# Inner high triples in one line of rows over five tiles, moved by 17 moves, with the constant in a column of both tiles of moments and the low sums early

## The chip, the cores and the metric

One core of one Trainium2 chip. The time is the device time of one execution in microseconds. Engines are named as in the profile: PE is TensorE (PEld its weight loads), DVE VectorE, ACT ScalarE, POOL GpSimd, SP SyncE (SPq its DMA issues).

## The reference

Two layers of a compressed interaction network over 512 rows of 26 fields with 32 values each, in float32, with weights of 128 x 26 x 26 and 128 x 128 x 26:

```python
def _cin_layer(x_prev, x0, W, b):
    return jnp.einsum('bik,bjk,hij->bhk', x_prev, x0, W) + b[None, :, None]

x1 = _cin_layer(inputs, inputs, W1, b1)
x2 = _cin_layer(x1, inputs, W2, b2)
return jnp.sum(jnp.concatenate([x1, x2], axis=1), axis=-1)      # (512, 256)
```

So the first 128 outputs of a row are sums over pairs of fields of `sum_k x_i x_j`, and the last 128 are sums over triples of `sum_k x_i x_j x_l`. The kernel computes the moments of pairs and triples of fields of each row, and multiplies them by coefficients made from the weights.

## The kernel before

The 26 fields are halves of 13, each split in NA = 7 and NB = 6 fields. The pairs within one half are AA = 28, BB = 21 and AB = 42 products, LL = 91 in all. There are two tiles of moments: a low one, the 91 pair products of the low half against all 26 fields and ones, and a high one (105 rows: pairs of the high half, a row of ones, and 13 fields alone).

**Blocks.** The batch is done in 8 blocks of 64 rows. For a block, DVE makes `prods` (`products`, lines 385 to 397), SP loads the fields placed on diagonals (`x_diag`), PE multiplies the two (`fill`, line 493), and ACT copies each PSUM bank to `moments` (`keep`, line 596). Blocks 0 to 3 make chunk 0 and blocks 4 to 7 make chunk 1, 256 rows each.

**Coefficients.** Between blocks 1 and 2, PE multiplies the weights of both layers for each of 26 fields, and ACT copies the result to `d[:, j, :]`, one j at a time (line 612, `kept` counts them). After blocks 2 and 3, `d` is folded: the coefficients of a triple, which stand under several orders of its fields, are added to `s` (`fold`, line 225 or 227; `fold_rect`, 235; `own`, 241, which adds the own product and waits for the folds by the semaphore `folded`). DVE folds the low and high slots and POOL those of `inner`. Then PE transposes `s` (line 542, 4 slots a bank, 32 slots in all), ACT copies `coef_hi` (618) and DVE makes the remainder `coef_lo` (467). Each float32 value is so split in two float32r parts. DVE does block 4's products between the sums and the first `coef_lo`, and block 4's first fill reuses the bank of the first transposes, so that it waits for `coef_lo_ready`.

**Moves.** Triples within one half have coefficients in several slots, and moments are brought to where they are used by DMAs from SBUF to SBUF: `move_high` (line 251) and `move_low` (255) add rows to the tiles of moments, `move_inner` (264, six DMAs) fills the tile `inner`, `move_cross` (270 and 273, eleven DMAs) the cross products of the first layer. For chunk 0 POOL issues all of these in this order. For chunk 1 SP issues high, low and inner, and POOL cross.

**Second layer.** For each chunk, slots 0 to 12 (high), 13 to 25 (low) and 26 to 31 (inner) are taken in 13 batches. ACT makes the high part of a batch's values (`split`, line 637; at batch 10, the first of `inner`, it waits until all moves of `move_inner` have landed), DVE the low part (479), PE three matmuls for each slot (566, 567, 568). ACT is kept at most five batches ahead by `value_used`. For chunk 1 PE does batches 0 to 9, then `first_part` (553, it waits for `move_cross`), then batches 10 to 12. Then ACT adds the bias (659) and SP stores.

Of the kernel before, what the change touches and what calls it, by code (L numbers as in the profile page):

```python
# [28 lines left out]
CONST = AA + BB  # L29
# [20 lines left out]
INNER = 6  # L50
BC = BB + 1
# [3 lines left out]
ROWS = [HIGH_K] * HALF + [LOW_K] * HALF + [128] * 2 + [4 * AA - 2 * (AA - BC)] * (INNER - 2)  # L55
assert ROWS[-1] == 100

# [15 lines left out]
TURNS = SLOTS // 4  # L73
# [12 lines left out]
def pieces_before(t):  # L86
# [8 lines left out]
           (26, 28), (28, 30), (30, 32)]  # L95
# [6 lines left out]
def build(nc, x_ext, x_cols, diag_first, w_pairs, w1_t, w2_t, b2, eye, out_t):  # L102
    with ExitStack() as ctx:
# [113 lines left out]
        def fold(engine, at, slots, pieces, j0, x_at, slot_step, field_step, base):  # L217

            s0, s1 = slots
            for row, n, p, q in pieces:  # L220
                dims = [[slot_step, s1 - s0], [DW + field_step, n]]
                out = s[:, s0:s1, at + row:at + row + n]
# [7 lines left out]
        def fold_rect(at, slots, j0, x_at, slot_step, field_step):  # L230
            s0, s1 = slots
            out = s[:, s0:s1, at:at + AB].rearrange("p s (a b) -> p s a b", b=NB)
            one = w(j0 + NA, x_at, [[slot_step, s1 - s0], [field_step, NA], [DW, NB]])
            two = w(j0, x_at + NA * field_step, [[slot_step, s1 - s0], [DW, NA], [field_step, NB]])
            return nc.vector.tensor_tensor(out, one, two, ALU.add)  # L235

        def own(engine, at, slots, base):
            s0, s1 = slots
            n = base.shape[2]
            out = s[:, s0:s1, at:at + n]  # L240
            return engine.tensor_tensor(out, out, base, ALU.add)  # L241

        x0, low_y, high_at = LL, AB_AT, LL + CROSS
        high_y = high_at + CONST + 1
        in_a = d[:, HALF + NA:M, high_at:high_at + AA]
        in_b = d[:, HALF:HALF + 6, high_at + AA:high_at + CONST]
        in_last = d[:, HALF + 6:HALF + 7, high_at + AA:high_at + CONST]

# [76 lines left out]
        def _(pool):  # L325
# [8 lines left out]
            nc.gpsimd.memset(s[:, S_LOW:S_INNER, LL:LOW_MOVED], 0.0).then_inc(placed, 1)  # L334
            nc.gpsimd.memset(s[:, S_LOW:S_INNER, LOW_K:], 0.0).then_inc(placed, 1)
            nc.gpsimd.memset(s[:, S_INNER + 1, 100 + BC:], 0.0).then_inc(placed, 1)
            nc.gpsimd.memset(s[:, S_INNER + 2:, 100:], 0.0).then_inc(placed, 1)
            pool.wait_ge(kept, C_FILL + M)
            high = LL + CROSS
            nc.gpsimd.tensor_copy(s[:, S_LOW:S_LOW + NA, LOW_MOVED:LOW_K], d[:, 0:NA, 0:AA]).then_inc(placed, 1)  # L340
            nc.gpsimd.tensor_copy(s[:, NA:HALF, HIGH_MOVED:HIGH_K], d[:, NA:HALF, AA:AB_AT]).then_inc(placed, 1)
            nc.gpsimd.tensor_copy(s[:, 0:HALF, CONST:CONST + 1],
                                  d[:, 0:HALF, high + CONST:high + CONST + 1]).then_inc(placed, 1)
            nc.gpsimd.tensor_copy(s[:, S_INNER:, 0:BC],
                                  d[:, HALF + NA:M, high + AA:high + AA + BC]).then_inc(placed, 1)
            nc.gpsimd.tensor_copy(s[:, S_INNER:, BC + BB:2 * BC],
                                  d[:, HALF:HALF + 6, high + CONST:high + CONST + 1]).then_inc(placed, 1)
            nc.gpsimd.tensor_copy(s[:, S_INNER:, 2 * BC + AA:100],
                                  d[:, HALF:HALF + 6, high:high + AA]).then_inc(placed, 1)
            nc.gpsimd.tensor_copy(s[:, S_INNER, 100:], d[:, HALF + 6, high:high + AA]).then_inc(placed, 1)  # L350
            nc.gpsimd.tensor_copy(s[:, S_INNER + 1, 100 + BB:100 + BC],
                                  d[:, HALF + 6, high + CONST:high + CONST + 1]).then_inc(placed, 1)


            fold(nc.gpsimd, 2 * BC, (S_INNER, SLOTS), A_PIECES, HALF, high_y, 1, NB, in_a)
            fold(nc.gpsimd, BC, (S_INNER, SLOTS), B_PIECES, HALF + NA, high_y, NB, 1, in_b)
            fold(nc.gpsimd, 100, (S_INNER + 1, S_INNER + 2), B_PIECES, HALF + NA, high_y + 6 * NB, NB, 1, in_last
                 ).then_inc(inner_folded, 1)
            pool.wait_ge(inner_folded, 1)
            own(nc.gpsimd, 2 * BC + NA, (S_INNER, SLOTS), in_a[:, :, NA:])  # L360
            own(nc.gpsimd, BC + NB, (S_INNER, SLOTS), in_b[:, :, NB:])
            own(nc.gpsimd, 100 + NB, (S_INNER + 1, S_INNER + 2), in_last[:, :, NB:]).then_inc(inner_ready, 1)
# [9 lines left out]
        PLACED = 14  # L372

        @block.vector
        def _(dve):
            def products(t, g0, g1):
# [25 lines left out]
            for p in prods:  # L402
                nc.vector.memset(p[:, :, LL + CONST:LL + CONST + 1], 1.0).then_inc(ones_set, 1)
# [37 lines left out]
            fold(nc.vector, 0, low_t, A_PIECES, 0, x0, 1, HALF, base)  # L441
            fold(nc.vector, AA, low_t, B_PIECES, NA, x0 + NA * HALF, 1, HALF, base[:, :, AA:])
            fold_rect(AB_AT, low_t, 0, x0, 1, HALF)
            in_low = d[:, NA:HALF, 0:AA]
            fold(nc.vector, LOW_MOVED, (S_LOW + NA, S_INNER), A_PIECES, 0, low_y, 1, NB, in_low)
            in_high = d[:, 0:NA, AA:AB_AT]
            fold(nc.vector, HIGH_MOVED, (0, NA), B_PIECES, NA, low_y, NB, 1, in_high).then_inc(folded, 1)

            base2 = d[:, 0:HALF, high_at:high_at + HH]
            fold(nc.vector, 0, high_t, A_PIECES, HALF, x0, HALF, 1, base2)  # L450
            fold(nc.vector, AA, high_t, B_PIECES, HALF + NA, x0 + NA, HALF, 1, base2[:, :, AA:])
            fold_rect(CONST + 1, high_t, HALF, x0, HALF, 1).then_inc(folded, 1)

            dve.wait_ge(folded, 1)
            own(nc.vector, NA, low_t, base[:, :, NA:AA])
            own(nc.vector, AA + NB, low_t, base[:, :, AA + NB:])
            own(nc.vector, LOW_MOVED + NA, (S_LOW + NA, S_INNER), in_low[:, :, NA:])
            own(nc.vector, HIGH_MOVED + NB, (0, NA), in_high[:, :, NB:])
            dve.wait_ge(folded, 2)
            own(nc.vector, NA, high_t, base2[:, :, NA:AA])  # L460
            own(nc.vector, AA + NB, high_t, base2[:, :, AA + NB:CONST])
            own(nc.vector, CONST + 1, high_t, base2[:, :, CONST + 1:]).then_inc(sums_ready, 1)

            block_products(4)
            for m in range(TURNS):
                dve.wait_ge(kept, TURN_FILL + m + 1)
                nc.vector.tensor_tensor(coef_lo(4 * m, 4 * m + 4),  # L467
                                        bank(TURN_FILL + m).rearrange("p (s h) -> p s h", h=H),
                                        coef_hi[:, 4 * m:4 * m + 4, :].bitcast(F32), ALU.subtract
                                        ).then_inc(coef_lo_ready, 1)  # L470
# [13 lines left out]
        def _(pe):  # L484
# [52 lines left out]
            for m in range(TURNS):  # L537
# [3 lines left out]
                for i in range(4):  # L541
                    last = nc.tensor.transpose(bank(TURN_FILL + m)[:, i * H:(i + 1) * H], s[:, 4 * m + i, :],
                                               ident[:, :])
# [38 lines left out]
        def _(act):  # L582
# [3 lines left out]
            nc.scalar.activation(warm[:, :], prods[1][:, 0, LL + CONST:LL + CONST + 1], ACT.Copy)  # L586
# [29 lines left out]
            for m in range(TURNS):  # L616
                act.wait_ge(filled, TURN_FILL + m + 1)
                nc.scalar.activation(coef_hi[:, 4 * m:4 * m + 4, :],
                                     bank(TURN_FILL + m).rearrange("p (s h) -> p s h", h=H), ACT.Copy
                                     ).then_inc(kept, 1)  # L620
# [130 lines left out]
```

## Time and profile before

| | us |
|---|---|
| median of 2 runs (102.3 to 102.44) | 102.37 |
| the profiled execution | 102.65 |
| its span, first to last instruction | 100.8 |
| PE busy (granted clock 1.00 throughout) | 95.6 |
| DVE busy | 76.4 |
| ACT busy | 71.8 |
| POOL busy | 28.4 |

Busy time is a share of the span of the profiled execution; DMA issues on SP are not counted as busy. The time of an execution holds 1.85 us outside the span.

### The profile page before, as it was taken

What the parts mean: (1) busy time and instruction counts of PE and PEld (TensorE: products, weight loads), DVE (VectorE), ACT (ScalarE), POOL (GpSimd) and SP (SyncE); (2) the same over time, 40 slices, a digit from 0 to 9 for tenths busy, and PEclk for the clock granted to TensorE, in tenths of its full rate; (3) what the DMA queues carried; (4) which work ended last, traced back from release to release, by engine and by line L of the source; (5) the groups of instructions that cost most, each with busy time, mean ns of one, the idle gap of its engine ahead of it and who ended that gap; (6) DMA issues with size and microseconds to landing.
All of it is one profiled execution on the core that took longest, in us unless ns stands there. A gap on an engine that the chain in (4) does not pass through costs nothing.

```text
span 100.8 us, 2231 instructions
## 1 busy us (share of the span) xinstructions
PE 95.6 (95%) x844; PEld 94.6 (94%) x844; DVE 76.4 (76%) x199; ACT 71.8 (71%) x137; POOL 28.4 (28%) x72
## 2 busy tenths in 40 slices
PE   5999999999999999967999999999999999999990
PEld 5999999999999999866999999999999999999980
DVE  0898967899926999999999999401588978997400
ACT  4127799999997677659667767769989679885211
POOL 7200000110006999269992000000069600000000
PEclk9999999999999999999999999999999999999999
DMA  2999994260000005159597653000019786200011
GB/s 70 300 289 395 401 300 116 52 156 0 3 6 0 0 10 130 71 129 181 108 191 164 108 133 81 10 6 0 0 48 150 120 136 166 85 0 0 0 52 52
DMA packets 6170, 10.64 MB, mean 106 GB/s; under 512 B 1652, under 2 KB 4374, under 8 KB 6062
## 3 DMA queue, kind: packets, MB, share of 16 engines
q1 hardware_dynamic: 4384, 8.17, 30.1%
q0 software_dynamic: 1056, 1.67, 9.0%
q10 hardware_dynamic: 720, 0.66, 2.5%
q8 instruction: 6, 0.10, 0.5%
q14 instruction: 4, 0.03, 0.1%
HBM read 6.98 MB, written 0.52 MB: 74 GB/s over the span
## 4 chain that ended last, share of the span: by engine, by line
PE 61%; ACT 18%; DVE 16%; issue 1%
PE ps L493 32%; ACT d L612 11%; PE ps L567 8%; PE ps L568 8%; PE ps L566 8%; DVE s L227 5%; PE ps L487 4%; ACT moments L596 3%; ACT w_hi L608 3%; DVE s L241 3%; PE ps L553 3%; DVE s L235 2%; DVE prods L397 2%; DVE s L225 1%; DVE prods L389 1%
## 5 line engine op out<-in xcount | busy, mean ns | idle before, releaser
L493 PE MATMUL ps<-x_diag,prods 128*92 128x108 f32 (+1 forms) x512 | 49.9, 259 | 0.7 <-DVE coef_lo_a L467 0.7
L493 PEld LDWEIGHTS ps<-x_diag,prods 128*92 128x92 f32 (+1 forms) x512 | 49.5, 166 | 1.0 <-DVE prods L397 0.9
L596 ACT ACTIVATE moments<-ps 105x432 f32<-105x432 f32 x64 | 33.6, 529 | 16.1 <-PE ps L493 16.1
L479 DVE TENSOR_TENSOR value_lo<-moments,value_hi 126x768 fp32r<-126x768 f32 (+3 forms) x20 | 16.2, 848 | 8.2 <-ACT value_hi L637 7.8
L566 PE MATMUL ps<-value_hi,coef_hi 126*128 126x256 f32 (+3 forms) x64 | 18.5, 289 | 0.0
L567 PE MATMUL ps<-value_lo,coef_hi 126*128 126x256 f32 (+3 forms) x64 | 18.1, 283 | 0.0
L637 ACT ACTIVATE value_hi<-moments 126x768 fp32r<-126x768 f32 (+3 forms) x20 | 14.5, 758 | 1.5 <-PE ps L568 1.2
L397 DVE TENSOR_TENSOR prods<-x_ring 128x672 f32<-128x672 f32 (+1 forms) x17 | 13.7, 808 | 0.0
L567 PEld LDWEIGHTS ps<-value_lo,coef_hi 126*128 126x128 f32 (+3 forms) x64 | 12.3, 192 | 0.1
L566 PEld LDWEIGHTS ps<-value_hi,coef_hi 126*128 126x128 f32 (+3 forms) x64 | 12.3, 192 | 0.1
L389 DVE TENSOR_TENSOR prods<-x_ring 128x448 f32<-128x448 f32 (+1 forms) x17 | 10.0, 589 | 2.7 <-DMA x_ring<-x_ext 2.7
L612 ACT ACTIVATE d<-ps 128x352 f32<-128x352 f32 x26 | 11.3, 477 | 0.3
L568 PE MATMUL ps<-value_hi,coef_lo_b 120*128 120x256 f32 (+3 forms) x40 | 11.3, 283 | 0.0
L273 POOL DMA_DIRECT2D second<-moments x18 | 9.2, 517 | 0.0
L527 PE MATMUL ps<-w_hi 128*128 128x352 f32 x26 | 8.5, 328 | 0.0
L528 PE MATMUL ps<-w_lo,w_hi 128*128 128x352 f32 x26 | 8.3, 321 | 0.0
L529 PE MATMUL ps<-w_hi,w_lo 128*128 128x352 f32 x26 | 8.3, 320 | 0.0
L270 POOL DMA_DIRECT2D moments<-moments x4 | 2.4, 594 | 20.4 <-ACT moments L596 20.4
L568 PEld LDWEIGHTS ps<-value_hi,coef_lo_b 120*128 120x128 f32 (+3 forms) x40 | 7.7, 192 | 0.0
L391 DVE TENSOR_TENSOR prods<-x_ring 128x288 f32<-128x288 f32 (+1 forms) x17 | 7.4, 433 | 0.0
L568 PE MATMUL ps<-value_hi,coef_lo_a 126*128 126x256 f32 x24 | 6.8, 283 | 0.0
L227 DVE TENSOR_TENSOR s<-d 128x13 f32<-128x13 f32 (+16 forms) x33 | 5.9, 245 | 0.0
(62 smaller groups left out, 106.2 us busy)
## 6 DMA issues: line engine op xcount, KB each, us to landing
x_ring<-x_ext SPq DMA_DIRECT2D x7, 288.0 KB, 4.0
x_diag<-x_cols SPq DMA_DIRECT2D x24, 54.0 KB, 2.0
w_raw<-w_t SPq DMA_DIRECT2D x1, 896.0 KB, 8.3
w_raw<-w_t SPq DMA_DIRECT2D x1, 768.0 KB, 6.6
out_t<-res SPq DMA_DIRECT2D x4, 128.0 KB, 1.7
x_diag<-diag_first ACTq DMA_DIRECT2D x1, 432.0 KB, 4.2
u_raw<-w_t SPq DMA_DIRECT2D x1, 384.0 KB, 8.2
moments<-moments POOLq DMA_DIRECT2D x1, 364.0 KB, 7.5
```

What stands on the lines that cost most here:

```text
L227: last = engine.tensor_tensor(out, one, w(j0 + p, x_at + q * field_step, dims), ALU.add)
L273: queue.dma_start(second[c][HALF * i:HALF * (i + 1), :], alone[:, MC + 4 + i, :]).then_inc(moved_cross[c], 16)
L389: nc.vector.tensor_tensor(pairs(0, LL, [[NA, 4], [1, NA]]), fields(0, [[XH, 2], [0, 4], [1, NA]]), fields(0, [[XH, 2], [1, 4], [1, NA]]), ...
L397: nc.vector.tensor_tensor(pairs(AB_AT, LL + 1, [[NB, NA], [1, NB]]), fields(0, [[XH, 2], [1, NA], [0, NB]]), fields(XB, [[XH, 2], [0, NA], ...
L479: nc.vector.tensor_tensor(value_lo[v % RING][0:rows, 0:n, :], values(c, u0, u1), value_hi[v % RING][0:rows, 0:n, :].bitcast(F32), ALU.subtract
L493: last = nc.tensor.matmul(bank(n)[0:rows, g * WIDTH:(g + 1) * WIDTH], prods[slot][:, q * PER_BANK + g, columns], x_diag[slot][:, :, q * PE ...
L566: nc.tensor.matmul(out, coef_hi[0:rows, u, :], hi, start=u == 0, stop=False)
L567: nc.tensor.matmul(out, coef_hi[0:rows, u, :], lo, start=False, stop=False)
L568: last = nc.tensor.matmul(out, coef_lo(u, u + 1)[0:rows, 0, :], hi, start=False, stop=u == SLOTS - 1)
L596: nc.scalar.activation(moments[t // 4][0:rows, MC * half:MC * (half + 1), b0:b0 + NB_BANK], bank(n)[0:rows, 0:PER_BANK * WIDTH].rearrange( ...
L612: nc.scalar.activation(d[:, j, :], bank(C_FILL + j)[:, 0:DW], ACT.Copy).then_inc(kept, 1)
L637: nc.scalar.activation(value_hi[v % RING][0:rows, 0:n, :], values(c, u0, u1), ACT.Copy).then_inc(value_hi_ready, 1)
```

## The change

The triples inside the high half are 13 groups ("thirds") of up to AA + BB = 49 rows. Before, they were packed by hand in six slots of `inner` of 128, 128 and four times 100 rows, by six moves of up to six slots each. Now the 13 groups stand one behind the other, 13 x 49 = 637 rows, cut at each 128 rows into five slots of 128, 128, 128, 128 and 125 rows. Each group is a move of its own, and the four groups that cross a border are two moves, so that there are 17 moves of 8 to 49 rows with 1 KB each. Slots go from 32 to 31, and the last batch has one slot. The eighth bank of transposes holds three.

The column of ones now stands at LL, between the low and the high products, and belongs to both tiles of moments (before, the low tile had a row there that its coefficients multiplied by 0). `products` writes the high half one column further on, and the weights' columns are placed accordingly. `s` has fewer places to clear, and POOL counts 10 instead of 14 steps in `placed`.

On DVE, the folds for the rows that `move_low` and `move_high` add (`low_aa`, `low_bb`) now come first and wait only for the first 13 copies of `d`. Their `own` additions follow at once, behind a wait for `folded`. Two `own` additions of the high slots have become one. On POOL, three copies wait for 13 copies of `d` too, and the inner folds are two groups (6 slots of A, 7 slots of B) instead of three.

```diff
-INNER = 6
-BC = BB + 1
+INNER = 5
+AABB = AA + BB
...
-ROWS = [HIGH_K] * HALF + [LOW_K] * HALF + [128] * 2 + [4 * AA - 2 * (AA - BC)] * (INNER - 2)
+INNER_ROWS = AABB * HALF
+ROWS = [HIGH_K] * HALF + [LOW_K] * HALF + [128] * (INNER - 1) + [INNER_ROWS - 128 * (INNER - 1)]
...
-           (26, 28), (28, 30), (30, 32)]
+           (26, 28), (28, 30), (30, 31)]
...
-        INNER_MOVES = [(0, 0, AA, BC, 7, 6), (BC, 0, AA, BC, 0, 6), (2 * BC, 0, 0, AA, 7, 6),
-                       (2 * BC + AA, 0, 0, AA, 0, 6), (100, 0, 0, AA, 6, 1), (100, 1, AA, AA, 6, 1)]
+        INNER_MOVES = []
+        for third in range(HALF):
+            at, end = AABB * third, AABB * (third + 1)
+            while at < end:
+                stop = min(end, (at // 128 + 1) * 128)
+                INNER_MOVES.append((third, at - AABB * third, at, stop - at))
+                at = stop
...
-            for row, slot, r0, n, s0, count in INNER_MOVES:
-                queue.dma_start(inner[c][row:row + n, slot:slot + count, :],
-                                moments[c][r0:r0 + n, high + s0:high + s0 + count, :]).then_inc(moved_inner[c], 16)
+            for third, row, at, n in INNER_MOVES:
+                queue.dma_start(inner[c][at % 128:at % 128 + n, at // 128, :],
+                                moments[c][1 + row:1 + row + n, high + third, :]).then_inc(moved_inner[c], 16)
...
+            dve.wait_ge(w2_lo_ready, len(W2_PARTS))
+            dve.wait_ge(kept, C_FILL + HALF)
+            fold(nc.vector, (S_LOW + NA) * H + LOW_MOVED, H, A_PIECES, 0, low_y, 1, NB, low_aa)
+            fold(nc.vector, HIGH_MOVED, H, B_PIECES, NA, low_y, NB, 1, low_bb).then_inc(folded, 1)
+            dve.wait_ge(folded, 1)
+            own(nc.vector, (S_LOW + NA) * H + LOW_MOVED, H, low_aa, NA)
+            own(nc.vector, HIGH_MOVED, H, low_bb, NB)
             dve.wait_ge(kept, C_FILL + M)
```

On DVE, behind blocks 2 and 3's products and ahead of the sums (`s` takes the sums, `d` the coefficients), there stood before:

```order
L434 TENSOR_TENSOR u_t<-u_raw 128x384 [waits small_loaded]
L435 TENSOR_SCALAR b_k<-b_raw 128x1
L225 TENSOR_TENSOR s<-d 128x13x7 [waits kept]
L227 TENSOR_TENSOR s<-d 128x13x6
L227 TENSOR_TENSOR s<-d 128x13
```

At the same place stands now the first of the small folds; its wait for `kept` is for 13 copies.

```order
L442 TENSOR_TENSOR u_t<-u_raw 128x384 [waits small_loaded]
L443 TENSOR_SCALAR b_k<-b_raw 128x1
L235 TENSOR_TENSOR s<-d 128x6x7 [waits kept,w2_lo_ready]
L237 TENSOR_TENSOR s<-d 128x6x6
L237 TENSOR_TENSOR s<-d 128x6
```

And where they end, before the large folds with their wait for all 26 copies:

```order
L237 TENSOR_TENSOR s<-d 128x7x2
L237 TENSOR_TENSOR s<-d 128x7x3
L250 TENSOR_TENSOR s<-s,d 128x6x21 [waits folded]
L250 TENSOR_TENSOR s<-s,d 128x7x15
L235 TENSOR_TENSOR s<-d 128x13x7 [waits kept]
L237 TENSOR_TENSOR s<-d 128x13x6
```

The thirteen folds of six and seven slots and two additions have moved ahead of the sums of 13 slots.

On SP, after the blocks (rows x elements; 256 elements are 1 KB), the moves of chunk 1 were:

```order
L251 DMA moments<-moments 21x3328 [waits kept]
L255 DMA moments<-moments 28x3328
L264 DMA inner<-moments 22x1536 x2
L264 DMA inner<-moments 28x1536 x2
L264 DMA inner<-moments 28x256 x2
L320 DMA out_t<-res 128x256 [waits res_ready] x4
```

The same place now, first the head and then the tail:

```order
L262 DMA moments<-moments 21x3328 [waits kept]
L266 DMA moments<-moments 28x3328
L281 DMA inner<-moments 49x256 x2
L281 DMA inner<-moments 30x256
L281 DMA inner<-moments 19x256
L281 DMA inner<-moments 49x256 x2
L281 DMA inner<-moments 11x256
L281 DMA inner<-moments 38x256
L281 DMA inner<-moments 49x256
L281 DMA inner<-moments 41x256
L281 DMA inner<-moments 8x256
```

```order
L281 DMA inner<-moments 49x256 x2
L281 DMA inner<-moments 22x256
L281 DMA inner<-moments 27x256
L281 DMA inner<-moments 49x256 x2
L337 DMA out_t<-res 128x256 [waits res_ready] x4
```

Between them stands nothing else; the stores of the results come behind seventeen moves instead of six.

## Rows read from the trace of the kernel before

**Rows 1.** Windows: length, busy time of each engine (instructions), clock, DMA share, GB/s.

```profile
73.00:95.00 22.00, 22.00 (x181) 21.86 (x180) 18.45 (x24) 16.81 (x27) 5.77 (x11) 1.00 0.42 81
```

**Rows 2.** Timeline, PE, 42 to 49: start, us, line, operands, count, idle before.

```profile
41.76 1.01 PE L493 MATMUL ps<-x_diag,prods 128*105 128x108 f32 x9
43.69 3.69 PE L542 MATMUL ps<-ident,s 128*128 128x128 f32 x32 [0.91 <-DVE s L241]
48.06 1.16 PE L493 MATMUL ps<-x_diag,prods 128*105 128x108 f32 x10 [0.68 <-DVE coef_lo_a L467]
```

**Rows 3.** Timeline, DVE, 24 to 50.

```profile
31.18 0.31 DVE L225 TENSOR_TENSOR s<-d 128x91 f32<-128x91 f32 x1 [2.92 <-ACT d L612]
...
34.89 0.22 DVE L225 TENSOR_TENSOR s<-d 128x42 f32<-128x42 f32 x1
...
36.80 0.31 DVE L225 TENSOR_TENSOR s<-d 128x91 f32<-128x91 f32 x1
...
40.30 3.04 DVE L241 TENSOR_TENSOR s<-s,d 128x273 f32<-128x273 f32 x7
...
47.23 1.87 DVE L467 TENSOR_TENSOR coef_lo_a<-ps,coef_hi 128x512 fp32r<-128x512 f32 x3
```

**Rows 4.** The chain that ended last, in order of time: start, us, what.

```profile
48.06 24.50 PE ps L493 x256
...
94.75 1.30 PE ps L553 x6
96.06 0.12 PE ps L566
```

**Rows 5.** Lines by form, DVE, 31 to 44: busy us, mean ns.

```profile
L241 DVE TENSOR_TENSOR s<-s,d 128x126 f32<-128x126 f32 x1 | 0.3, 277 | 0.0
...
L241 DVE TENSOR_TENSOR s<-s,d 128x105 f32<-128x105 f32 x1 | 0.3, 257 | 0.0
```

**Rows 6.** Timeline, POOL, 16 to 80.

```profile
39.00 1.92 POOL L241 TENSOR_TENSOR s<-s,d 128x126 f32<-128x126 f32 x3
...
44.83 2.98 POOL L264 DMA_DIRECT2D inner<-moments  x6
...
48.97 4.58 POOL L273 DMA_DIRECT2D second<-moments  x9
```

**Rows 7.** Timeline, SP's DMA issues, 36 to 101.

```profile
54.37 2.89 SPq L281 DMA_DIRECT2D x_diag<-x_cols  x4
```

**Rows 8.** Timeline of SP's DMA issues in windows of one issue each, 74 to 84.

```profile
74.57 0.80 SPq L255 DMA_DIRECT2D moments<-moments  x1
75.40 1.91 SPq L264 DMA_DIRECT2D inner<-moments  x1
77.36 2.00 SPq L264 DMA_DIRECT2D inner<-moments  x1
79.40 0.77 SPq L264 DMA_DIRECT2D inner<-moments  x1
80.21 1.07 SPq L264 DMA_DIRECT2D inner<-moments  x1
81.32 1.45 SPq L264 DMA_DIRECT2D inner<-moments  x1
82.82 0.76 SPq L264 DMA_DIRECT2D inner<-moments  x1
```

**Rows 9.** Timelines, ACT and DVE, 72 to 101: chunk 1's batch 10.

```profile
91.25 0.63 ACT L637 ACTIVATE value_hi<-inner 128x512 fp32r<-128x512 f32 x1 [0.51 <-PE ps L568]
...
91.92 0.69 DVE L479 TENSOR_TENSOR value_lo<-inner,value_hi 128x512 fp32r<-128x512 f32 x1 [0.20 <-ACT value_hi L637]
```

**Rows 10.** The page's DMA issues: KB each, median us to landing.

```profile
x_diag<-x_cols SPq DMA_DIRECT2D x24, 54.0 KB, 2.0
...
out_t<-res SPq DMA_DIRECT2D x4, 128.0 KB, 1.7
```

**Rows 11.** The page's DMA queues: packets, MB, share of 16 engines.

```profile
q1 hardware_dynamic: 4384, 8.17, 30.1%
```

More of the change, by code:

```diff
@@ L215, in w, with sums, fold @@
             return bass.AP(tensor=d, offset=j * DW + column, ap=[[M * DW, 128]] + dims)
-        def fold(engine, at, slots, pieces, j0, x_at, slot_step, field_step, base):
-            s0, s1 = slots
+        def sums(at, step, count, row, n):
+            return bass.AP(tensor=s, offset=at + row, ap=[[SLOTS * H, 128], [step, count], [1, n]])
+        def fold(engine, at, step, pieces, j0, x_at, third_step, field_step, base):
+            count = base.shape[1]
             for row, n, p, q in pieces:
-                dims = [[slot_step, s1 - s0], [DW + field_step, n]]
-                out = s[:, s0:s1, at + row:at + row + n]
+                dims = [[third_step, count], [DW + field_step, n]]
+                out = sums(at, step, count, row, n)
                 one = w(j0 + q, x_at + p * field_step, dims)
@@ L228, in fold, with fold_rect, own @@
             return last
-        def fold_rect(at, slots, j0, x_at, slot_step, field_step):
+        def fold_rect(at, slots, j0, x_at, third_step, field_step):
             s0, s1 = slots
             out = s[:, s0:s1, at:at + AB].rearrange("p s (a b) -> p s a b", b=NB)
-            one = w(j0 + NA, x_at, [[slot_step, s1 - s0], [field_step, NA], [DW, NB]])
-            two = w(j0, x_at + NA * field_step, [[slot_step, s1 - s0], [DW, NA], [field_step, NB]])
+            one = w(j0 + NA, x_at, [[third_step, s1 - s0], [field_step, NA], [DW, NB]])
+            two = w(j0, x_at + NA * field_step, [[third_step, s1 - s0], [DW, NA], [field_step, NB]])
             return nc.vector.tensor_tensor(out, one, two, ALU.add)
[L237 to L241, printed above, removed]
-        x0, low_y, high_at = LL, AB_AT, LL + CROSS
[L244 to L247, printed above, removed]
+        def own(engine, at, step, base, row=0):
+            out = sums(at, step, base.shape[1], row, base.shape[2] - row)
+            return engine.tensor_tensor(out, out, base[:, :, row:], ALU.add)
+        x0, low_y, high_at = LL, AB_AT, LL + CROSS
+        high_y = high_at + 1 + AABB
+        low_aa, low_bb = d[:, NA:HALF, 0:AA], d[:, 0:NA, AA:AB_AT]
+        high_aa = d[:, HALF + NA:M, high_at + 1:high_at + 1 + AA]
+        high_bb = d[:, HALF:HALF + NA, high_at + 1 + AA:high_at + 1 + AABB]
+        INNER_AA, INNER_BB = S_INNER * H + NA * AABB, S_INNER * H + AA
         def move_high(queue, c):
@@ L355, in _ @@
[L355 to L358, printed above, removed]
+            nc.gpsimd.tensor_copy(s[:, 0:HALF, 0:1], d[:, 0:HALF, high_at:high_at + 1]).then_inc(placed, 1)
+            pool.wait_ge(kept, C_FILL + M)
+            nc.gpsimd.tensor_copy(s[:, S_LOW:S_INNER, CONST:CONST + 1], d[:, HALF:M, high_at:high_at + 1]
+                                  ).then_inc(placed, 1)
@@ new lines, in _ @@
+            nc.gpsimd.tensor_copy(sums(S_INNER * H, AABB, NA, 0, AA),
+                                  d[:, HALF:HALF + NA, high_at + 1:high_at + 1 + AA]).then_inc(placed, 1)
+            nc.gpsimd.tensor_copy(sums(S_INNER * H + NA * AABB, AABB, NB, AA, BB),
+                                  d[:, HALF + NA:M, high_at + 1 + AA:high_at + 1 + AABB]).then_inc(placed, 1)
+            fold(nc.gpsimd, INNER_AA, AABB, A_PIECES, HALF, high_y, 1, NB, high_aa)
+            fold(nc.gpsimd, INNER_BB, AABB, B_PIECES, HALF + NA, high_y, NB, 1, high_bb).then_inc(inner_folded, 1)
@@ L449, in _ @@
[L449 to L457, printed above, removed]
@@ new lines, in _ @@
+            fold_rect(AB_AT, (S_LOW, S_INNER), 0, x0, 1, HALF).then_inc(folded, 1)
+            base2 = d[:, 0:HALF, high_at + 1:high_at + HH]
+            fold(nc.vector, 1, H, A_PIECES, HALF, x0, HALF, 1, base2[:, :, 0:AA])
+            fold(nc.vector, 1 + AA, H, B_PIECES, HALF + NA, x0 + NA, HALF, 1, base2[:, :, AA:AABB])
+            fold_rect(1 + AABB, (0, HALF), HALF, x0, HALF, 1).then_inc(folded, 1)
+            dve.wait_ge(folded, 2)
+            own(nc.vector, S_LOW * H, H, base[:, :, 0:AA], NA)
@@ L540, in _ @@
                 pe.wait_ge(kept, TURN_FILL + m - BANKS + 1)
-                for i in range(4):
-                    last = nc.tensor.transpose(bank(TURN_FILL + m)[:, i * H:(i + 1) * H], s[:, 4 * m + i, :],
+                for u in range(4 * m, min(4 * m + 4, SLOTS)):
+                    last = nc.tensor.transpose(bank(TURN_FILL + m)[:, u % 4 * H:(u % 4 + 1) * H], s[:, u, :],
                                                ident[:, :])
@@ L719 @@
     own = both(HALF)
-    pairs[:, :, high:high + CONST] = own[:, :, 0:CONST]
-    pairs[0, :, high + CONST] = b1
-    pairs[:, :, high + CONST + 1:] = own[:, :, CONST:]
+    pairs[0, :, high] = b1
+    pairs[:, :, high + 1:] = own
     w1_t = np.zeros((128, 2, 3, H), np.float32)
```

69 lines of the change are left out of this document (24 added, 45 removed).

## The prediction

> **What bounds the kernel now.** I read the windows of busy time first, then TensorE's own order of time, then the engines that it waits for, and last the queue that issues the moves. From 73 to 95 us TensorE is busy for the whole 22.00 us at a granted clock of 1.00 [rows 1]: there each matmul that goes is time that goes. In the middle there are two holes [rows 2]: 0.91 us before the 32 transposes at 43.69, put down to VectorE's sums, and 0.68 us before block 4's first moment matmul at 48.06, put down to VectorE's first low part of the coefficients. VectorE in turn begins its sums at 31.18 after 2.92 us without work, waiting for ScalarE's copies of `d` [rows 3]. So three places count: VectorE from 28 to 48, the matmul triples from 73 on, and whatever brings `inner` to the end of chunk 1.
>
> **The change part by part.** *One slot less.* Slots go from 32 to 31. Each slot costs three matmuls in each chunk, 0.12 us each on the chain [rows 4]: 2 x 3 x 0.12 = 0.72 us, on the path, since TensorE has no gap there [rows 1]. One transpose goes too: 3.69/32 = 0.12 us [rows 2]. The 13th batch of each chunk has one slot, so ScalarE and VectorE do less there; they are ahead of TensorE, so I count nothing.
>
> *Low sums early.* The six-slot and seven-slot folds stand from 34.89 to 36.80, 1.91 us [rows 3]. Their two additions of the own product take 0.28 and 0.26 us alone [rows 5], overlapping in the pipeline: about 0.4 together. They now wait for the 13th copy of `d` instead of the 26th, and run in the 2.92 us in which VectorE waits: 2.3 us of work fits, with 0.6 us left for the added wait for `folded`. Queued behind that wait is the whole of VectorE's line, so if it overran, the large sums would start later by the excess; I take 0, with up to 0.3 us as the bound. Two of the high sums' own additions become one, 0.07 us less or so. VectorE's sums end 2.3 us earlier, at 43.34 - 2.3 = 41.0 us.
>
> TensorE finishes block 3's moments at 43.69 - 0.91 = 42.78 us [rows 2], so it no longer waits for VectorE there, and 0.91 us go. GpSimd is the next candidate: it ended its inner sums at 40.9 us [rows 6], and it loses a third fold of six instructions and an own addition while its B fold gains a seventh slot, so it is not later than 40.9. Next, VectorE does block 4's products, 47.23 - 43.34 = 3.9 us [rows 3], from 41.0 to 44.9, and its first low part is done near 45.6. TensorE's 31 transposes end at 42.78 + 3.57 = 46.35. The second hole, 0.68 us, goes too. Both limits hold with 0.7 us to spare at least, so I count the whole: **0.91 + 0.68 + 0.12 + 0.72 = 2.43 us** of gain.
>
> *17 moves for 6, chunk 0.* These go out on GpSimd, where six took 2.98 us, 0.50 each [rows 6]. Seventeen take 8.5. Behind them in the same queue stand the eleven moves of the cross products, which ended at 48.97 + 4.58 = 53.55 and now end near 59; they are first wanted by TensorE behind block 7, at 48.06 + 24.50 [rows 4] less 1.7, or 70.9. The bound on landing is 9 us or so, so this is hidden; if a landing took 12 us it would not be.
>
> One more queue is touched: SP issues the diagonal tiles of block 6 from 54.37, which took 2.89 us for four [rows 7] while the earlier moves were in flight. Four blocks take 24.50 us [rows 4], so block 6 starts 2 x 6.1 us after 48.06, at 60.3, and no wait is seen there. Everything shifts alike, but the moves of chunk 0 now last longer beside it: 0 to 1 us, and I take 0, since the bytes are fewer.
>
> *17 moves for 6, chunk 1.* These go out on SP, and here the price is large. Six moves took from 75.40 to 83.58, 1.91, 2.00, 0.77, 1.07, 1.45 and 0.76 us [rows 8]. The size doesn't set it: a move of 28 rows of 1 KB took 1.45 and 0.76, one of six times the bytes 0.77 and 1.07. An issue costs at least 0.76 whatever it carries, and the low move, with nothing in front but the high move, took 0.80. The first two waited longer, while the high and low moves were in flight. ScalarE's split of batch 10 waits for all seventeen.
>
> When must they have landed? ScalarE began batch 10 of chunk 1 at 91.25, and VectorE ended its low part at 91.92 + 0.69 = 92.61 [rows 9], so 1.36 us lie between arrival and the matmuls. TensorE reached these after the first part of the sums, at 94.75 + 1.30 = 96.05 [rows 4]; with chunk 0 shorter by 0.36 that is 95.7. So an arrival up to 95.7 - 1.4 = **94.3 us** (in the times of before, since the start of the moves shifts along) costs nothing; each us later is a us of idle TensorE.
>
> When do they land? The first two as before, so the third begins at 79.40. Fifteen remain. At the floor, 0.76 plus a gap of 0.05, the last begins at 79.40 + 14 x 0.81 = 90.7. At the mean of the last four of before, 1.01 + 0.05, it begins at 94.2. At the mean of all six, 1.36 + 0.05, with no special first two, it begins at 75.40 + 16 x 1.41 = 98.0. I take 0.99 a piece, nearer to the last four, since the high and low moves are gone by then but the cross products are not: 79.40 + 14 x 0.99 = 93.3. From issue to landing a lightly loaded queue takes 1.7 (stores) to 2.0 us (diagonal tiles) [rows 10]; with more in flight I add 2.3. Arrival is at 95.6, **1.3 us too late**.
>
> The Trainium skill (page DMA: Bandwidth & Descriptors, section Rules for kernel authors) says to coalesce many small transfers, since below 64 KB one pays mostly overhead. The 28 KB moves of [rows 8], no cheaper to issue than 168 KB, agree with it; it speaks against cutting 637 KB into 17 pieces.
>
> **The sum.** The profiled execution took 102.65 us, its span 100.8. 102.65 - 2.43 + 1.3 = 101.5. The runs' median lies 0.28 below the profiled one, so I predict 101.2 us, 1.1% below 102.37. That is inside the 2% that a measurement of this kernel can tell from no change.
>
> **The rivals.** *The moves land in time* (A). If an issue costs under 0.90 us with its gap, 79.40 + 14 x 0.90 + 2.3 = 94.3 and nothing is lost: 102.37 - 2.43 = 99.9 us, 2.4% faster. For it: three of the seven issues lie at 0.76 to 0.80, and the transfers in flight would be smaller. Against: two of the last four were above 1.
>
> *SP is the bound of the end* (B), slower than before. If each of the seventeen costs the mean of the six, the last one begins at 98.0 and lands at 100.3, 6.0 us late: 102.37 - 2.43 + 6.0 = 105.9 us, 3.5% slower. It decides from 98.8 us on, that is, from 1.22 us an issue after the first two. For it: 1.91, 2.00 and 1.45 in six. Against: the two longest fall in the time of the high and low moves, which are the same as before and over by 82 or so.
>
> *A move with few rows of its own rides on few DMA engines* (C). The packets of SP's queue took 30.1% of 16 x 100.8 us over 4384 packets, 0.11 us each [rows 11]. A 41-row move on one DMA engine would then take 4.5 us and a 19-row one 2.1. If one engine carried a quarter of the 637 rows, about 150, that is 16.6 us from 77 on, to 93.6 at best and 97 if it is fed as the issues come: 99.9 to 102.7 us. The page just named (section Why a DMA increments its semaphore by 16 and not by 1) states such a rule: the engine count is the largest number up to 16 that divides the rows. By that rule 49 rows use seven engines, and the pieces of 19 and 41 rows use one; an estimate from it puts 151 rows on the first engine. Nothing in the rows shows which engine a packet used.
>
> *The middle does not close* (D). Were VectorE's sums not what TensorE waits for at 43.69, only 0.84 us would be gained: 102.37 - 0.84 + 1.3 = 102.8. Against it: the waits name VectorE at both holes, and GpSimd is done at 40.9.
>
> **How the numbers follow.** The forecast, late by 0.4 to 4.4 us because of the issues, has 0.47 and a range of its own from 100.3 to 104.4. A has 0.30, B 0.14, C 0.05 (between the forecast and A), D 0.04. Faster by over 2% (below 100.3) is A and a little of C: 0.32. Slower by over 2% (above 104.4) is B and a rest: 0.15. Same is 0.53. The range reaches down to A's 99.9 with 0.2 for its spread, and up to the middle of B, 104.9.
>
> **What would show it.** In the changed profile: no hole before the transposes, and the second one gone; 31 transposes; VectorE's sums ended near 41. Seventeen issues on SP that end near 94 in the times of before, some 1.7 earlier in its own, and ScalarE's batch 10 of chunk 1 waiting on `inner`, with TensorE idle for about a us after the first part. If that wait is absent, A holds; if it is over 4 us, B. I am wrong altogether if GpSimd's moves hold back block 6's tiles, or if VectorE's early folds overrun the time in which it waited.

## The result, and the profile after

| | before | changed |
|---|---|---|
| median, us | 102.39 (10 runs, 102.26 to 103.06) | 99.47 (11 runs, 99.29 to 100.62) |
| the profiled execution, us | 102.65 | 99.73 |
| its span, us | 100.8 | 97.9 |

The ratio is 0.9728, with a 95% interval of 0.9696 to 0.9761: 2.7% faster. A ratio leaves out executions over 1.5% longer than the fastest of the same kernel, save where the text says that all count. I had predicted 101.2 us, and 99.7 as the lower end of the range. What happened is rival A, and a little more.

TensorE's timeline in the changed kernel answers to [rows 2, 4]:

```profile
30.30 12.29 PE L501 MATMUL ps<-x_diag,prods 128*105 128x108 f32 x128
42.43 3.55 PE L550 MATMUL ps<-ident,s 128*128 128x128 f32 x31
45.88 24.46 PE L501 MATMUL ps<-x_diag,prods 128*105 128x108 f32 x256
```

No row ends in a bracket: both holes are gone, there are 31 transposes, and block 4 begins 2.18 us earlier. For the sum by pieces two rows of before are needed that were not shown, from the timelines of TensorE and ScalarE:

```profile
30.49 12.29 PE L493 MATMUL ps<-x_diag,prods 128*105 128x108 f32 x128
98.25 0.47 ACT L659 ACTIVATE res<-ps,b_k 128x256 f32<-128x256 f32 x1 [1.77 <-PE ps L568]
```

The last bias addition starts at 95.31 in the changed kernel (below), 2.94 us earlier. The pieces, each as the difference of two starts: 0.19 before block 3 (30.49 to 30.30), which I don't count as the change's, as in the experiments below block 3 begins anywhere between 30.04 and 30.99; 1.07 up to the transposes (13.20 to 12.13); 0.92 up to block 4 (4.37 to 3.45); 0.76 from there on (50.19 to 49.43).

VectorE's timeline answers to [rows 3]:

```profile
28.32 0.22 DVE L235 TENSOR_TENSOR s<-d 128x42 f32<-128x42 f32 x1
...
29.89 0.47 DVE L250 TENSOR_TENSOR s<-s,d 128x126 f32<-128x126 f32 x2
31.00 0.32 DVE L235 TENSOR_TENSOR s<-d 128x91 f32<-128x91 f32 x1 [0.64 <-ACT d L620]
...
38.70 2.46 DVE L250 TENSOR_TENSOR s<-s,d 128x273 f32<-128x273 f32 x4
...
45.06 1.87 DVE L477 TENSOR_TENSOR coef_lo_a<-ps,coef_hi 128x512 fp32r<-128x512 f32 x3
```

The low folds run from 28.32 to 30.36, and 0.64 us of the old wait is left. The sums end at 41.16, where I had worked out 41.0, and the low part begins at 45.06. GpSimd's moves of chunk 0, against [rows 6]:

```profile
44.64 8.66 POOL L281 DMA_DIRECT2D inner<-moments  x17
53.29 1.17 POOL L287 DMA_DIRECT2D moments<-moments  x2
54.46 4.63 POOL L290 DMA_DIRECT2D second<-moments  x9
```

The end at 59.09 is the 59 of the prediction. SP's issues of chunk 1, one a window, against [rows 8]; the rows left out lie between 0.62 and 0.79 us:

```profile
73.20 1.84 SPq L281 DMA_DIRECT2D inner<-moments  x1
75.08 1.94 SPq L281 DMA_DIRECT2D inner<-moments  x1
77.06 0.79 SPq L281 DMA_DIRECT2D inner<-moments  x1
77.90 0.62 SPq L281 DMA_DIRECT2D inner<-moments  x1
...
83.03 0.69 SPq L281 DMA_DIRECT2D inner<-moments  x1
...
87.59 0.69 SPq L281 DMA_DIRECT2D inner<-moments  x1
```

From the third issue to the last 14 steps take 10.53 us, 0.75 each with the gap. ScalarE's timeline at the end, against [rows 9], and TensorE's there:

```profile
89.72 1.48 ACT L643 ACTIVATE value_hi<-inner 128x512 fp32r<-128x512 f32 x3 [1.55 <-DMA inner<-moments]
...
95.31 0.47 ACT L665 ACTIVATE res<-ps,b_k 128x256 f32<-128x256 f32 x1 [1.41 <-PE ps L576]
```

```profile
92.02 1.03 PE L561 MATMUL ps<-moments,u_t 118*128 118x256 f32 x4
...
93.13 0.47 PE L574 MATMUL ps<-value_hi,coef_hi 128*128 128x256 f32 x1
```

ScalarE does wait for the moves, 1.55 us. But it starts 3.41 us before TensorE's batch 10 at 93.13, and 1.36 us are needed between the two [rows 9]: 2.05 us to spare. A record can begin before the work in front of it is over; by the chain of what ended last, from which the prediction took its limit, the first part ends and batch 10 begins at 92.18 + 1.30 = 93.48, and 2.40 us are to spare. That chain is now nearly all TensorE:

```profile
92.18 1.30 PE ps L561 x6
```

```profile
PE 96%; ACT 0%; issue 0%; DVE 0%
```

### The profile page after: what moved, and what is told of

The parts are those of the page before. It is cut to its first block, busy times and chain, and to the rows that moved or that the text cites. A ratio compares the mean times of both kernels' runs of the same rounds, so it can differ in the third digit from the quotient of the medians.

```text
span 97.9 us, 2228 instructions
## 1 busy us (share of the span) xinstructions
PE 94.1 (96%) x837; PEld 93.2 (95%) x837; DVE 75.6 (77%) x198; ACT 70.7 (72%) x137; POOL 34.3 (35%) x72
## 4 chain that ended last, share of the span: by engine, by line
PE 96%; ACT 0%; issue 0%; DVE 0%
PE ps L501 50%; PE ps L576 8%; PE ps L574 8%; PE ps L575 8%; PE ps L535 4%; PE ps L495 4%; PE ps L536 4%; PE ps L537 4%; PE ps L550 3%; PE ps L561 3%; ACT res L665 0%; DVE still L409 0%
## 5 line engine op out<-in xcount | busy, mean ns | idle before, releaser
L501 PEld LDWEIGHTS ps<-x_diag,prods 128*92 128x92 f32 (+1 forms) x512 | 49.0, 164 | 0.5 <-issue 0.4
L501 PE MATMUL ps<-x_diag,prods 128*92 128x108 f32 (+1 forms) x512 | 49.3, 257 | 0.1
L574 PE MATMUL ps<-value_hi,coef_hi 126*128 126x256 f32 (+3 forms) x62 | 17.9, 289 | 0.0
L575 PE MATMUL ps<-value_lo,coef_hi 126*128 126x256 f32 (+3 forms) x62 | 17.5, 283 | 0.0
L576 PE MATMUL ps<-value_hi,coef_lo_b 120*128 120x256 f32 (+3 forms) x38 | 10.7, 283 | 0.0
L281 POOL DMA_DIRECT2D inner<-moments x17 | 8.7, 519 | 0.0
```

Source lines behind the costliest of these rows:

```text
L501: last = nc.tensor.matmul(bank(n)[0:rows, g * WIDTH:(g + 1) * WIDTH], prods[slot][:, q * PER_BANK + g, columns], x_diag[slot][:, :, q * PE ...
L574: nc.tensor.matmul(out, coef_hi[0:rows, u, :], hi, start=u == 0, stop=False)
L575: nc.tensor.matmul(out, coef_hi[0:rows, u, :], lo, start=False, stop=False)
L576: last = nc.tensor.matmul(out, coef_lo(u, u + 1)[0:rows, 0, :], hi, start=False, stop=u == SLOTS - 1)
```

## The experiments

**The middle alone undone.** `late_low` is the changed kernel with the low sums waiting for all copies again:

```diff
-            dve.wait_ge(kept, C_FILL + HALF)
+            dve.wait_ge(kept, C_FILL + M)
```

> The changed kernel with one number put back: the low sums wait for all 26 copies of d, as before. Theory 1: VectorE's sums end some 2.4 us later, near 43.3, and both holes are back: 99.5 + 1.6 to 2.1 = 101.1 to 101.6 us, ratio to before 0.988 to 0.992; what is left of the gain, 0.8 to 1.2 us, is the slot. Rival (the low sums have no part in it, the rest of the change gains 2.9): 99.5 us as the changed kernel.

101.7 us, ratio 0.9887 (0.9821 to 0.9952). TensorE's timeline has both holes again:

```profile
43.57 3.58 PE L550 MATMUL ps<-ident,s 128*128 128x128 f32 x31 [0.80 <-ACT moments L604]
48.03 24.18 PE L501 MATMUL ps<-x_diag,prods 128*105 128x108 f32 x253 [0.89 <-DVE coef_lo_a L477]
```

The profile puts the first hole down to ScalarE's last copy of block 3, which ended at 43.33. The first transposes need only an older copy, though, and VectorE's sums, which they do need, ended at 43.31, as late as before: the hole is VectorE's again.

So the change without VectorE's early sums, above all one slot less, is worth 1.1% (0.5 to 1.8%), and the early sums, on top, the remaining 1.6%.

**The middle alone done.** `early_only` is the kernel before, with the two low folds and their own additions moved up as in the change (their lines at the old place go and are not shown); the slots and the six moves stay.

```diff
+            dve.wait_ge(kept, C_FILL + HALF)
+            fold(nc.vector, LOW_MOVED, (S_LOW + NA, S_INNER), A_PIECES, 0, low_y, 1, NB, in_low)
+            fold(nc.vector, HIGH_MOVED, (0, NA), B_PIECES, NA, low_y, NB, 1, in_high).then_inc(folded, 1)
+            dve.wait_ge(folded, 1)
+            own(nc.vector, LOW_MOVED + NA, (S_LOW + NA, S_INNER), in_low[:, :, NA:])
+            own(nc.vector, HIGH_MOVED + NB, (0, NA), in_high[:, :, NB:])
             dve.wait_ge(kept, C_FILL + M)
```

> The kernel before with the low sums early and nothing else (six slots of inner, six moves, 32 transposes). Theory 1: the two holes of TensorE come from VectorE's line, so both close: in the profile no idle time before the transposes at about 42.6 and none before block 4; 0.91 + 0.68 as the records show them, and up to 0.3 more because the records of neighbouring matmuls overlap where there is no hole. 102.4 - 1.6 to 1.9 = 100.5 to 100.8 us, ratio 0.982 to 0.984. Rival (the gain sits in the slot, the column of ones or the moves): under 0.8 us of gain, 101.6 or more. Rival (GpSimd becomes the bound of the middle): a hole of 0.3 us or more stays before the seventh bank of transposes.

A miss: 103.01 us, ratio 0.9989 (0.9936 to 1.0041), no gain at all. TensorE's timeline shows why:

```profile
42.40 3.66 PE L545 MATMUL ps<-ident,s 128*128 128x128 f32 x32
46.08 12.38 PE L496 MATMUL ps<-x_diag,prods 128*105 128x108 f32 x128
60.23 12.34 PE L496 MATMUL ps<-x_diag,prods 128*105 128x108 f32 x128 [1.76 <-issue]
```

Both holes closed, and a new one of 1.76 us opened before block 6. SP's and GpSimd's timelines of the same kernel:

```profile
52.40 2.75 SPq L281 DMA_DIRECT2D x_diag<-x_cols  x4
```

```profile
43.43 0.69 POOL L251 DMA_DIRECT2D moments<-moments  x1 [1.11 <-ACT moments L599]
...
44.62 2.97 POOL L264 DMA_DIRECT2D inner<-moments  x6
...
48.74 4.68 POOL L273 DMA_DIRECT2D second<-moments  x9
```

Block 6's diagonal tiles are issued 2.0 us earlier than before [rows 7] and wanted 2.0 us earlier, while GpSimd's moves, which follow chunk 0's last moments, stand only 0.2 us earlier than in [rows 6]. The tiles have closed up on the moves. "Issue" says only that the profile shows nothing that TensorE waited for; in the program a block begins when all four of its tiles have landed. How long block 6's took from issue to landing, before and here (least, median, most):

```profile
DMA to landing us min/median/max: 4.0/4.1/4.2
```

```profile
DMA to landing us min/median/max: 4.1/5.8/6.2
```

The last one lands at 60.1 here, and block 6 begins at 60.23; VectorE's products for it had been done at 58.92. So the hole is the wait for the tiles. Three experiments on this kernel ask what in the moves holds them up.

**Shorter runs, same six moves.** `early_1kb` pads each slot of chunk 0's inner tile, so that no run is over 1 KB:

```diff
-        inner = [sb("inner0", [128, INNER, CHUNK]), None]
+        inner = [sb("inner0", [128, INNER, CHUNK + 8])[:, :, 0:CHUNK], None]
```

> The kernel with only the low sums early, and a gap of 32 bytes behind each slot's row of chunk 0's inner tile, so that its six moves can't write runs over 1 KB, but are issued as six as before, with the same bytes at the same time. Theory P (length of the runs): the wait of 1.76 us before block 6 goes, ratio about 0.982. Theories Q (backlog of six quick moves) and R (cross moves): the wait stays between 1.2 and 2.2 us, ratio 0.99 to 1.00.

Ratio 1.0064 (1.0003 to 1.0125): theory P falls. In the execution that was profiled, of 107.15 us, the hole is larger still. TensorE's timeline, and the windows 58 to 62 and 64 to 66:

```profile
62.30 15.13 PE L496 MATMUL ps<-x_diag,prods 128*105 128x108 f32 x128 [3.40 <-issue]
```

```profile
58.00:62.00 4.00, 0.90 (x10) 0.71 (x8) 2.09 (x7) 1.06 (x2) 0.00 (x0) 0.92 0.77 144
64.00:66.00 2.00, 2.00 (x14) 2.00 (x13) 2.00 (x7) 1.02 (x2) 0.00 (x0) 0.50 0.00 0
```

After this hole the granted clock is 0.50, the level of 1.2 GHz, and block 6 is slow as well as late. After the 1.76 us of `early_only` it stayed at 1.00.

**The inner moves cut by slot.** `early_by_slot` issues chunk 0's inner moves as 26, of one slot each, with the same bytes:

```diff
+                moves = [(row, slot + i, r0, n, s0 + i, 1)
+                         for row, slot, r0, n, s0, count in INNER_MOVES for i in range(count)]
```

> The kernel with only the low sums early had closed both holes of the middle and lost the gain again at block 6, where TensorE waited 1.76 us for the diagonal tiles. Here, on top of that, chunk 0's six inner moves are cut by slot into 26 moves of 1 KB a row; the bytes, the slots and the sums stay the same. Theory P (the long contiguous runs of up to 6 KB hold up the tiles) and theory Q (six moves handed over within 3 us, and the cross moves right behind them, make a backlog ahead of the tiles): the 1.76-us wait goes, and the ratio to before falls to about 0.982 (100.6 to 100.9 us where before is 102.5). Theory R (it is the cross moves' traffic at the time of the tiles): GpSimd issues the cross moves later, some 10 us behind, so they fall behind block 6's tiles too, and the wait also goes here; only the next two kernels tell R from P and Q. If no theory holds and the wait stays, the ratio stays at 0.99 to 1.00.

101.35 us, ratio 0.9862 (0.9773 to 0.995); the hole is gone. The moves have 22 or 28 rows as before, so it isn't the rows of a move that made it.

**The cross moves held back.** `early_cross_late`:

```diff
+            pool.wait_ge(kept, LATE_FILL + 2 * FILLS)
             move_cross(pool, 0)
```

> The kernel with only the low sums early, where GpSimd holds back chunk 0's eleven cross moves until block 5's moments are copied, some 12 us later, so that their traffic no longer stands beside the diagonal tiles of block 6. Theory R (cross moves): the wait of 1.76 us before block 6 goes and the ratio falls to about 0.982. Theories P and Q (the inner moves themselves): the wait stays above 1.2 us, ratio 0.99 to 1.00. The cross products are wanted by TensorE only behind block 7, at about 69 us, so the delay itself should cost nothing.

101.35 us (all four executions, 100.22 to 102.75), ratio 0.9859 (0.9741 to 0.9976); gone too. So far theory R fits all three.

**The cross moves in other places of the changed kernel.** `after_cross_mid` and `after_cross_first`, of which the first is shown:

```diff
-            move_inner(pool, 0)
+            move_inner(pool, 0, 0, 6)
             move_cross(pool, 0)
+            move_inner(pool, 0, 6)
```

> The changed kernel with the same 17 and 11 moves of chunk 0, where GpSimd issues the eleven cross moves behind the sixth inner move, at 47.7 to 53.4 us, as the kernel with only the low sums early did, and the other eleven inner moves behind them. Theory R (the cross moves, issued right ahead of block 6's diagonal tiles, hold these up; 17 moves help only because the cross moves stand behind them): a hole of 1 to 2.2 us before block 6 comes back, ratio to before 0.985 to 0.995. Rival theory U (the 17 moves leave the DMA engines less loaded than the six, wherever the cross moves stand): no hole over 0.3 us, ratio 0.971 to 0.976.

> The changed kernel with chunk 0's eleven cross moves ahead of all 17 inner moves on GpSimd, at 44.6 to 50.4 us, so that inner moves are issued while block 6's diagonal tiles are. Theory R in its narrow form (cross moves in flight beside the tiles): they are issued 1.8 us before the tiles, and landed 6.5 us after their issue where they were slowest, so a part is still in flight: a hole of 0 to 1.5 us, less than with the cross moves in the middle; ratio 0.972 to 0.988. Theory U: no hole, ratio 0.971 to 0.976. A hole as large as with the cross moves in the middle would say that it is any backlog on GpSimd's queue, not the cross moves as such.

99.46 us, ratio 0.9649 (0.9579 to 0.9719), and 99.42 us, ratio 0.9669 (0.9599 to 0.9739). Their kernel before took 103.32 us there, so the times, equal to the 99.47 of the change, say more than the ratios. Neither has a hole. Theory R falls: the cross moves stood at 48.4 to 54.3 in the first one, right ahead of the tiles as in `early_only`, and held up nothing. Theory U stands. The windows from 54 to 58 us of before, `early_only` and the changed kernel (the last two numbers are DMA share and GB/s):

```profile
54.00:58.00 4.00, 4.00 (x44) 4.00 (x43) 4.00 (x14) 2.80 (x6) 0.00 (x0) 1.00 0.72 130
```

```profile
54.00:58.00 4.00, 4.00 (x45) 4.00 (x44) 3.22 (x12) 2.85 (x6) 0.00 (x0) 1.00 0.93 167
```

```profile
54.00:58.00 4.00, 4.00 (x45) 4.00 (x44) 3.72 (x12) 2.85 (x6) 4.00 (x8) 1.00 0.66 157
```

The same DMA share for all seven kernels, with block 6's four tiles (us; the last column is worked out, without a hole, as block 4's start plus half of the four blocks' time):

| | DMA share, 54 to 58 | a tile from issue to landing | the last one landed | block 6 began |
|---|---|---|---|---|
| before | 0.72 | 4.0 to 4.2 | 59.8 | 60.3 |
| `early_only` | 0.93 | 4.1 to 6.2 | 60.1 | 60.23, hole |
| `early_1kb` | 1.01 | 6.2 to 7.8 | 62.2 | 62.30, hole |
| `early_by_slot` | 0.55 | 2.5 to 3.7 | 58.1 | 58.7 |
| `early_cross_late` | 0.56 | 2.2 to 3.9 | 56.7 | 57.9 |
| changed | 0.66 | 2.7 to 3.5 | 57.3 | 58.1 |
| `after_cross_mid` | 0.54 | 2.9 to 3.5 | 58.2 | 58.8 |

The two kernels with the hole have the highest shares, 0.93 and 1.01, and the latest tiles. In both, all of chunk 0's inner and cross moves had been handed over by 54.3 us; in the four without a hole that have the early sums, a part was still to come (GpSimd issues all through the window in three, and in `early_cross_late` the cross moves follow at 58.9). Before, all had been handed over too, but block 6 was wanted 2 us later, and even so only 0.5 us was to spare. So it is how much stands ahead of the tiles, not one kind of move. That the tiles land late is measured; that the DMA engines are still at work on the moves ahead of them is my reading of the share. The Trainium skill (page DMA: Bandwidth & Descriptors, section Rules for kernel authors) advises to merge small transfers, as most of the time under 64 KB is overhead. Here the measurement decides the other way: 26 moves of 22 or 28 KB beat the six of up to 168 KB by 1.3% (ratios 0.9862 and 0.9989, whose intervals just overlap), and the hole that the six left is gone: nobody waits for these moves, and the tiles come through sooner when they and what follows them are spread in time.

**More moves for chunk 1.** `moves19` and `moves26` cut two, and all nine, of the 49-row moves of chunk 1 in two; the rows that they carry are the same.

```diff
+        CUTS = {0: 48, 1: 47, 3: 32, 4: 45, 6: 42, 8: 40, 9: 35, 11: 33, 12: 24}
...
+            if k:
+                MORE_MOVES += [(third, row, at, k), (third, row + k, at + k, n - k)]
```

> The changed kernel with two of the 49-row moves of chunk 1 cut in two (24 and 25 rows), 19 moves on SP instead of 17. In the changed kernel ScalarE waits for the last move until 89.72, TensorE wants batch 10 at 93.13 and 1.36 us lie between, so 2.05 us are to spare. Theory 1 (moves in time until the spare time is used, then one us for each us): two issues of 0.7 to 0.8 more, arrival near 91.2, nothing lost: 99.5 us, ratio 0.972. Rival (ScalarE's wait of 1.5 us costs TensorE something already): 100.5 us or more. By the prediction's own price of 0.99 an issue the arrival is near 91.7, also without loss.

100.0 us, ratio 0.973 (0.9667 to 0.9794): nothing lost that can be told from the change's 0.9728. ScalarE's batch 10 starts 0.70 us later than in the changed kernel:

```profile
90.42 1.46 ACT L653 ACTIVATE value_hi<-inner 128x512 fp32r<-128x512 f32 x3 [2.53 <-DMA inner<-moments]
```

> The changed kernel with all nine 49-row moves of chunk 1 cut in two, at a different row each (48+1, 47+2, 32+17, 45+4, 42+7, 40+9, 35+14, 33+16, 24+25), 26 moves on SP. Theory 1: nine issues more at 0.6 to 0.8 each, arrival 5.3 to 7 us later, at 95 to 96.7, so TensorE idles 3.2 to 5 us before batch 10 of chunk 1: 102.7 to 104.5 us. By the prediction's price of 0.99 an issue it would be near 106. Rival (one move's few DMA engines set the landing, not the issues): cutting the rows spreads them otherwise and the landing stays within 1 us of 89.7, 99.5 us. The issue times of the pieces also tell whether an issue costs by its rows, by their divisors, or nothing of these.

105.18 us, ratio 1.0249 (1.018 to 1.0318), more than I had expected. SP's issues, ScalarE's batch 10, TensorE's first and some later matmuls of it, and the window 98 to 100:

```profile
73.28 21.61 SPq L291 DMA_DIRECT2D inner<-moments  x26
```

```profile
96.21 1.46 ACT L653 ACTIVATE value_hi<-inner 128x512 fp32r<-128x512 f32 x3 [7.99 <-DMA inner<-moments]
```

```profile
97.62 0.38 PE L584 MATMUL ps<-value_hi,coef_hi 128*128 128x256 f32 x1 [4.08 <-DVE value_lo L497]
...
98.61 0.41 PE L584 MATMUL ps<-value_hi,coef_hi 128*128 128x256 f32 x1
98.83 0.41 PE L585 MATMUL ps<-value_lo,coef_hi 128*128 128x256 f32 x1
```

```profile
98.00:100.00 2.00, 2.00 (x13) 2.00 (x12) 0.50 (x2) 0.00 (x0) 0.00 (x0) 0.55 0.20 66
```

Rival B's mechanism is real, and its point lies between 19 and 26 moves. The hole of 4.08 us is the arrival at 96.21 less 92.12 (the chain's 93.48 less 1.36). The rest is in the main the clock: after the hole it was granted at 0.55 in this window, near the level of 1.2 GHz, and matmuls begin 0.21 us apart instead of 0.12.

**What the first two waits are.** `high_low_pool` lets GpSimd issue chunk 1's high and low moves:

```diff
-            move_high(sp, 1)
-            move_low(sp, 1)
...
+            move_high(pool, 1)
+            move_low(pool, 1)
             move_cross(pool, 1)
```

> The changed kernel, with chunk 1's high and low moves (13 KB a row) issued by GpSimd ahead of its cross moves, so that SP has only the 17 inner moves. In the changed kernel the first two inner issues took 1.84 and 1.94 us and the rest 0.62 to 0.82. Theory S (SP's own queue is filled by the two big moves, and an issue waits for room in it): the first two take under 0.9 us here, and the last one starts about 2.5 us earlier, near 85 us. Theory T (the traffic of the big moves holds up any issue at that time): the first two still take over 1.5 us. The time stays between 99.3 and 100.3 us by both, since the moves have 2 us to spare already.

99.61 us in one run, as both theories had it. SP's first, third, fourth and fifth inner issues, one a window; the second took 0.71:

```profile
71.31 0.87 SPq L281 DMA_DIRECT2D inner<-moments  x1
...
72.98 2.00 SPq L281 DMA_DIRECT2D inner<-moments  x1
75.02 2.25 SPq L281 DMA_DIRECT2D inner<-moments  x1
77.31 0.78 SPq L281 DMA_DIRECT2D inner<-moments  x1
```

Neither theory holds as stated. The first two are cheap, as S said; the two long ones are now the third and fourth, at the same time as in the changed kernel (73.20 to 77.02 there). The last issue begins at 86.34 instead of 87.59, not near 85. So it isn't SP's queue full of its own big moves. Nor is it enough to be the third and fourth issue after a pause: in the changed kernel block 4's four diagonal tiles, from 36.56, took 1.70 us together, and block 6's, from 52.20 beside chunk 0's moves, 2.79. That leaves the traffic of that time; how it holds up an issue stays open.

## Why the prediction was wrong

*The middle:* right in its mechanism. Both holes were VectorE's, and the early folds, the sums and the low part came within 0.3 us of the times worked out.

*The size of the gain:* 2.43 forecast; 1.07 + 0.92 + 0.76 = 2.75 measured, and 0.19 before the change's place. The difference lies in the holes. A hole's idle time counts from the end of a matmul's record, but the next group's record normally starts before that end: block 3 begins at 30.30 and takes 12.29, to 42.59, while the transposes begin at 42.43. A hole of 0.91 us is therefore worth 1.07, and the second, 0.68, in the same way 0.78. The slot, 0.72, is right within 0.04.

*Chunk 1's moves on SP, the step that failed:* "I take 0.99 a piece, nearer to the last four". It measured 0.75 with the gap, and the floor that I had worked out, 0.81, was already too high. Over 14 steps that is 3.3 us. The rest of this step held: the third issue, 79.40 before, came at 77.06, 2.34 us earlier, of which 2.21 are the earlier start of the moves (73.64 to 71.43) and 0.13 the two long issues; ScalarE started 2.13 us behind the last issue, where I had added 2.3; and the limit, 94.3 in the times of before, is 92.12 + 2.21 there. So the moves arrived 2.4 us early by the chain instead of 1.3 us late, and no us was lost. Among the last four issues of before, 1.07 and 1.45 were in part waits and not the price [rows 8]: the same shapes took 0.77 and 0.76 beside them, and the move that took 1.45 took 0.76 in `early_only`, `early_1kb` and `early_cross_late`, which have the same six moves on SP. Of the fifteen in the changed kernel none is over 0.79. I had both kinds in front of me and took nearly their mean. `moves26` shows that the price, not the order, decides: (21.61 - 1.83 - 1.95 - 0.08) / 24 = 0.74 again (its first two take 1.83 and 1.95), and there it is too much.

*Block 6's tiles:* "0 to 1 us, and I take 0" came out right for a reason that I gave only half. I wrote that everything shifts alike, but it doesn't: closing the holes shifts the tiles by 2.0 us and chunk 0's moves by 0.2. With the six moves this cost 1.76 us and the whole gain of the early sums. That it cost nothing is owed to the 17 moves, which I had counted as a burden here: the 0 was luck.

*The rivals.* A came true. B needs more moves than the change has; its 98.0 also counts the gap twice, as the mean of 1.36 (8.18/6) holds it already, and should be 97.2. C falls: nothing waits for a slow engine at the end, since 2.13 us lie between the last issue and ScalarE's start, as for any light transfer [rows 10]. The Trainium skill's rule for the number of engines (page DMA: Bandwidth & Descriptors, section Why a DMA increments its semaphore by 16 and not by 1) isn't refuted by this, only my price of 0.11 us a packet for the busiest engine; no row shows which engine carried what. D falls with the holes.

## What to carry to other kernels

An issue that waits and an issue that costs look alike in a queue's rows: take the price from the shortest ones of the same shape, and ask of each longer one what it waited for, before their mean is multiplied by seventeen. When a hole closes, list what comes earlier with it and what doesn't; here the tiles moved up and the moves ahead of them did not, and the gain was lost at the next place unless those moves were spread. A gap at TensorE can cost more than its length, as the clock after it may be the lower one: it was after 4.08 us in `moves26`.

## What was not expected of the hardware

GpSimd's early copies of `d` were slow beside VectorE's products. The first and third of them in the changed kernel, and the same two sizes later, from GpSimd's timeline:

```profile
24.79 2.04 POOL L354 COPY s<-d 128x196 f32<-128x196 f32 x1 [4.66 <-ACT d L620]
...
27.00 1.40 POOL L356 COPY s<-d 128x13 f32<-128x13 f32 x1
31.02 0.30 POOL L358 COPY s<-d 128x13 f32<-128x13 f32 x1 [2.62 <-ACT d L620]
31.27 0.47 POOL L360 COPY s<-d 128x196 f32<-128x196 f32 x1
```

2.04 us against 0.47, and 1.40 against 0.30. VectorE was in its products of two tensors from 24.71 on in the first case, and in shorter additions of two tensors in the second. VectorE lost time too: its two copies between the products took 0.37 and 0.31 us, and 0.20 and 0.18 in `early_only`, where GpSimd makes no copies then. The Trainium skill (page SBUF — State Buffer, section Who interferes with whom) says that a VectorE instruction with two inputs in SBUF contends with a GpSimd instruction that reads SBUF. The rows agree with it; why the shorter additions cost GpSimd so much less, no run here shows. It cost TensorE nothing: GpSimd was waiting for `d` anyway, and VectorE had 0.64 us left.

The price of an issue doesn't follow the rows: moves of 41 and 19 rows took 0.62 us, of 8 rows 0.69, of 49 rows 0.69 to 0.78, and of 30 rows 0.79. With the pieces of `moves26`, behind the two long ones, it goes rather by the largest number up to 16 that divides the rows: 0.58 to 0.67 us where that is 1 to 4, 0.69 to 0.72 for 5 to 8, 0.71 to 0.78 for 9 to 12, 0.78 to 0.84 for 14 and 15, and 0.56 for 16 (16 and 32 rows). What makes it so, no run here shows. By this the moves of 22 and 28 rows before, from which the prediction took its floor, were among the dear ones.
